# Two-layer gated cross-attention on eight cores: the calls of every engine in another order, 13 idle matmuls left out

## The chip, the cores and the metric

The kernel runs on all 8 NeuronCores of one Trainium2 chip. Each core works on its own half (256 tokens) of one of four sequences and talks to no other core. The metric is the device time of the slowest core, in microseconds (us). Engines are TensorE (PE in the profile; PEld is its weight load), VectorE (DVE), ScalarE (ACT), GpSimd (POOL) and SyncE (SP), which here only issues DMAs.

## The reference, cut to what matters

Two layers, each a cross-attention to a context and an FFN, each added to x through a tanh gate. The second FFN is a mixture of three rank-8 adapters on dense weights; it stands in the last 20 us and is not touched.

```python
def attention(xn, ctx):                   # 16 heads of 16, 512 keys
    q, k, v = xn @ Wq, ctx @ Wk, ctx @ Wv # layer 1 with biases
    probs = softmax(q @ k.T * hd ** -0.5)
    return (probs @ v) @ Wo
def quant_act(x):                         # per token, to 8 bits
    scale = 127.0 / clip(max(abs(x), axis=-1), 1e-5, None)
    return clip(round(x * scale), -128.0, 127.0) / scale
def ffn0(x, w1, w2):                      # weights rounded to -1, 0, 1
    h = gelu(quant_act(x) @ quant_weight(w1).T)
    return quant_act(h) @ quant_weight(w2).T
x = x + tanh(g_xattn[0]) * attention0(layernorm(x), ctx)
x = x + tanh(g_ffn[0]) * ffn0(layernorm(x))
x = x + tanh(g_xattn[1]) * attention1(layernorm(x), ctx)
x = x + tanh(g_ffn[1]) * mixture_ffn(layernorm(x))
```

## The kernel before

**Tiles.** The 256 tokens are two tiles t of 128. The work of one attention layer is four groups N (tile t, half of the heads hh), so N = 0 to 3 in layer 0 and 4 to 7 in layer 1. A group has eight scores for its row maxima (score_for_max(q), q = 8N to 8N+7, L1185), eight scores for exp (score_for_exp(i), L1222, two matmuls each) and four products with the values (times_v(T), L1242, 16 recorded matmuls each).

**Scores with the maximum inside.** key_stack (L1106) and query_stack (L1166) spread the high and low halves of the projected keys and queries over 128 rows, so that one matmul gives a full-precision score. VectorE takes the negated row maximum of every head from PSUM (maximum(q), L753, one 128x512 reduction); transpose_maxima(N) (L1196) turns the eight columns of a group into rows; place_maxima(N, e) copies them into a row of the query stack, on ScalarE (L395) for even and VectorE (L760) for odd heads in layer 0 and on ScalarE for both in layer 1. Only then can score_for_exp of that group start, whose result goes through exp on ScalarE (exp_scores(i), L452). Every score for a maximum uses one of two PSUM banks, so score_for_max(q) waits until maximum(q-2) has read; scores for exp have three banks, and score_for_exp(i) waits for exp i-3.

**After the products.** take_products(N) copies them (ScalarE), transpose_products(N) (L1256) turns them, normalise(N) divides (L767, L769), attention_columns(layer, t, k) (L1295) and output(layer, t) (L1302) project them; residual(k) adds them and takes the statistics (L788 to L794), rstd(k) is GpSimd's power (L254), norm(k) applies it (L799).

**First FFN, once per tile.** quantise(t) (L805 to L815), quantised_columns(t) (L1311), up(t) (L1324), a table load and two Gelus on ScalarE (L399, L492) with a second table load back to exp, hidden_maxima(t) (L821 to L830), round_half(t) on ScalarE (L499) beside hidden_integers(t) on VectorE (L835, L839), hidden_columns(t) (L1338), copies of it on ScalarE (L395) and VectorE (L844), down(t) (L1347). The weights are summed (weight_sums: L477, L856), their mean scale is formed (weight_means L1268, weight_scales L862 to L869), GpSimd rounds them (round_weights L268, integer_weights L275), VectorE clips them (clip_weights L875). Tile 0's result goes through columns(1, 0) (L1131) and project(0) (L1149) to the queries of layer 1; tile 1's goes the same way while group 4's maxima already run.

**What sets the order.** Every engine has a list of calls written out by hand, run in that order; a call begins with waits on semaphores, and what stands behind a waiting call waits too. Nothing reorders them at run time. keep_clock(n, bank) (L1071) issues n idle 128x512 matmuls on zeros into a bank nobody reads; fifteen stand at the very start, 30 in the last part, and three, seven and three between the two attentions. The loads (SyncE and three on ScalarE's queue) are the same in both kernels.

## Time and profile before

| | us |
|---|---|
| median of 3 runs | 151.88 |
| lowest, highest | 151.77, 152.14 |
| the profiled execution's own time | 151.91 |
| its span on the slowest core (core 3) | 150.4 |
| spans of the 8 cores | 149.4 to 150.4 |
| TensorE busy | 136.8 |
| VectorE busy | 93.7 |
| ScalarE busy | 94.0 |
| GpSimd busy | 40.7 |

The granted TensorE clock of the cores was 0.997 to 1.000. Times in the profile count from the first instruction of the core; the span plus 1.5 us is the execution's time. A TensorE instruction's end is modelled and overlaps the next one's start, so its work is best read from start to start.

Along the span: loads, first LayerNorm and projections to 16 us; attention of layer 0 (groups 0 to 3) to about 57; first FFN of tile 0 and the switch to layer 1 to 76; first FFN of tile 1 under the first maxima of group 4 to 90; the rest of attention 1 to 122; its output and the LayerNorm to 130; the second FFN to the end.

### The profile page before, as it was taken

How to read it: one execution, taken by the hardware profiler on the slowest of the kernel's cores; microseconds unless marked ns; L12 is line 12 of the kernel's file. 1: busy time of each engine (PE TensorE's matmuls, PEld its weight loads, DVE VectorE, ACT ScalarE, POOL GpSimd, SP SyncE). 2: the span in 40 equal slices, each digit the busy share in tenths (PEclk: the TensorE clock that was granted, in tenths of full speed). 3: DMA queues.
4: the chain of work that ended last, by engine and by line, in shares of the span. 5: the costliest groups of instructions: out<-in, count | busy, mean ns of one | idle time of the engine just before them, and what ended most of it. 6: DMA issues, size and time to landing. Idle time of an engine off the chain costs nothing.

```text
span 150.4 us, 3859 instructions; the slowest of 8 cores (149.4 to 150.4 us)
## 1 busy us (share of the span) xinstructions
PE 136.8 (91%) x1176; PEld 97.2 (65%) x1176; DVE 93.7 (62%) x207; ACT 94.0 (63%) x184; POOL 40.7 (27%) x54
## 2 busy tenths in 40 slices
PE   5988999899999999889999779989999989999992
PEld 1346578676768764465756449666777845499791
DVE  5505986998998556766657886766680433213752
ACT  2635449697665789946589949796798930123810
POOL 7450000001916910001100079999500100100000
DMA  3949999960000000000000000000000000000002
GB/s 105 214 120 253 319 281 331 314 187 6 0 4 0 0 4 0 2 7 0 0 0 0 0 7 0 0 7 0 4 2 4 0 0 4 0 0 0 0 4 70
DMA packets 3442, 8.45 MB, mean 56 GB/s; under 512 B 768, under 2 KB 1408, under 8 KB 2912
## 3 DMA queue, kind: packets, MB, share of 16 engines
q1 hardware_dynamic: 2848, 7.62, 17.1%
q10 hardware_dynamic: 576, 0.59, 1.6%
q8 instruction: 11, 0.18, 0.5%
q14 instruction: 7, 0.06, 0.1%
HBM read 7.95 MB, written 0.26 MB: 55 GB/s over the span
## 4 chain that ended last, share of the span: by engine, by line
PE 76%; DVE 7%; issue 7%; DMA 4%; ACT 3%; ACTq 0%; DVEq 0%
PE PS L1185 12%; PE PS L1222 11%; PE PS L1242 9%; PE PS L1106 5%; PE PS L1071 4%; DMA wk_s<-wk 4%; PE PS L1652 4%; PE PS L1083 4%; PE PS L1166 3%; PE PS L1196 3%; PE PS L1683 3%; PE PS L1120 2%; PE PS L1302 2%; PE PS L1256 2%; DVE ha L821 2%
## 5 line engine op out<-in xcount | busy, mean ns | idle before, releaser
L753 DVE TENSOR_REDUCE mneg<-PS 128x1 f32<-128x512 f32 x64 | 42.4, 686 | 11.5 <-PE PS L1185 10.4
L452 ACT ACTIVATE prob<-PS 128x512 f32<-128x512 f32 x64 | 34.9, 599 | 8.3 <-PE PS L1222 7.6
L1185 PE MATMUL PS<-KS,QS 128*128 128x512 f32 x64 | 28.4, 464 | 0.6 <-issue 0.2
L1222 PE MATMUL PS<-QS,KS 128*128 128x256 f32 x128 | 24.5, 303 | 1.4 <-ACT QS L395 0.7
L1222 PEld LDWEIGHTS PS<-QS,KS 128*128 128x128 f32 x128 | 19.2, 189 | 6.6 <-issue 5.5
L1242 PE MATMUL PS<-prob,VS 128*32 128x128 f32 x512 | 18.5, 277 | 0.6 <-ACT prob L452 0.5
L1071 PE MATMUL PS<-idle 128*128 128x512 bf16 x58 | 16.0, 420 | 1.9 <-DVE idle L708 1.9
L395 ACT ACTIVATE QS<-PS 64x512 fp32r<-64x512 f32 (+1 forms) x24 | 14.2, 590 | 4.1 <-PE PS L1166 1.9
L1242 PEld LDWEIGHTS PS<-prob,VS 128*32 128x32 f32 x512 | 12.7, 109 | 5.6 <-issue 4.8
L1185 PEld LDWEIGHTS PS<-KS,QS 128*128 128x128 f32 x64 | 11.8, 188 | 5.9 <-issue 5.1
L254 POOL TENSOR_TENSOR rs<-rs,mhalf 128x1 f32<-128x1 f32 x6 | 3.3, 550 | 38.7 <-DVE rs L794 38.7
L433 ACT ACTIVATE KS<-PS,krow 128x512 fp32r<-128x512 f32 x15 | 9.9, 687 | 5.1 <-PE PS L1106 4.8
L1071 PEld LDWEIGHTS PS<-idle 128*128 128x128 bf16 x58 | 5.9, 107 | 9.1 <-issue 5.2
L1106 PE MATMUL PS<-Kp,ksel 128*128 128x512 f32 x32 | 10.3, 413 | 0.1
L1083 PE MATMUL PS<-ctxT_s,wk_s 128*128 128x512 f32 x16 | 8.4, 608 | 1.0 <-DMA wk_s<-wk 1.0
L399 ACT ACT_TABLE_LOAD x5 | 6.4, 1283 | 3.1 <-issue 3.0
L1120 PE MATMUL PS<-wv_s,ctxT_s 128*128 128x256 f32 x32 | 8.1, 381 | 0.0
L318 POOL TENSOR_SCALAR bvr<-ones,bqkv_s 128x128 f32<-128x128 f32 x2 | 0.7, 372 | 24.0 <-DMA bo_s<-bo 24.0
L1120 PEld LDWEIGHTS PS<-wv_s,ctxT_s 128*128 128x128 f32 x32 | 5.8, 189 | 1.2 <-issue 0.5
L1652 PE MATMUL PS<-Qp,W1h 128*128 128x256 f32 x32 | 6.4, 290 | 0.0
L395 ACT ACTIVATE attT<-PS 128x128 f32<-128x128 f32 x8 | 2.1, 278 | 6.9 <-PE PS L1295 6.9
L1106 PEld LDWEIGHTS PS<-Kp,ksel 128*128 128x128 f32 x32 | 5.3, 188 | 1.6 <-issue 0.9
(157 smaller groups left out, 223.8 us busy)
## 6 DMA issues: line engine op xcount, KB each, us to landing
W<-ffn_w SPq DMA_DIRECT2D x2, 1024.0 KB, 15.0
w1f<-ffn_w SPq DMA_DIRECT2D x1, 1024.0 KB, 7.4
w2f<-ffn_w SPq DMA_DIRECT2D x1, 1024.0 KB, 10.1
ctxT_s<-ctxT SPq DMA_DIRECT2D x2, 256.0 KB, 6.6
wv_s<-wv SPq DMA_DIRECT2D x2, 256.0 KB, 6.7
wo_s<-wo SPq DMA_DIRECT2D x2, 256.0 KB, 10.8
BRf<-ranks_out SPq DMA_DIRECT2D x1, 480.0 KB, 16.7
X<-x SPq DMA_DIRECT2D x1, 256.0 KB, 3.1
```

The lines of the kernel that those rows point to most:

```text
L395: A.activation(dst, src, ACT.Copy, **scale).then_inc(s, 1)
L433: A.activation(KS[:, p, :], PS[:, KS_BANKS[layer][p], :], ACT.Identity, bias=krow[:, 0:1]).then_inc(ks_act, 1)
L452: A.activation(probs[T % len(probs)][:, GH * b:GH * (b + 1), :].rearrange("p a t -> p (a t)"), PS[:, S2_BANKS[i % len(S2_BANKS)], :], ACT. ...
L753: V.tensor_reduce(mneg[:, N % 2, j // 2, col:col + 1], PS[:, q % 2, :], AX.X, ALU.max, negate=True).then_inc(s1_read, 1)
L1071: mm(PS[:, bank, 0:cols], idle[:, 0:P], idle[:, 0:cols], start=True, stop=True)
L1083: last = mm(PS[:, K_BANKS[layer][o], :], wk[layer][:, k, o * P:(o + 1) * P], ctxT[:, k, :], start=(k == 0), stop=(k == KT - 1))
L1106: last = mm(PS[:, bank, :], ksel[:, part, b, :], Kp[:, part, o, :], start=(part == 0), stop=(part == 1))
L1120: last = mm(PS[:, V_BANKS[layer][b], t * D:(t + 1) * D], ctxT[:, k, tile * P:(tile + 1) * P], wv[layer][:, k, :], start=(k == 0), stop=(k ...
L1185: mm(PS[:, q % 2, :], QS[:, PIECES * hh + j, tokens(t)], KS[:, p, :], start=True, stop=True).then_inc(s1_full, 1)
L1222: last = mm(PS[:, S2_BANKS[i % len(S2_BANKS)], pp * TQ:(pp + 1) * TQ], KS[:, p, tt * P:(tt + 1) * P], QS[:, 2 * p:2 * p + 2, tokens(t)], s ...
L1242: last = mm(PS[32 * j:32 * j + 32, PVB, a * P:(a + 1) * P], VS[:, tt, PIECES * hh + h, :], probs[T % len(probs)][:, h, :], start=(tt == 0 ...
L1652: mm(hidden(b), w[:, k, b * P:(b + 1) * P], xp[:, k, :], start=(b % 2 == 0 and k == 0 and w is W1h and xp is xTh), stop=False)
```

## The change

Only the lists of calls change; no function does. On TensorE, VectorE, ScalarE and GpSimd the calls of attention 0, of the switch and of attention 1 stand in another order. Of TensorE's 259 calls up to the second FFN 256 are left: keep_clock(3, 6), keep_clock(7, 6) and keep_clock(3, 3), 13 idle matmuls, are gone, and where the seven stood ahead of hidden_columns(1), key_stack(1, 6) and key_stack(1, 7) stand with scores for maxima between. The diff, cut to the places that the text below speaks of:

```diff
@@ gpsimd @@
             value_bias()
+            high_w1(0)
             round_weights(0, 0)
             round_weights(0, 1)
-            high_w1(0)
-            high_w1(1)
             round_weights(1, 0)
+            round_weights(1, 1)
+            scale_bias()
             integer_weights(0, 0)
...
@@ vector @@
             maximum(7)
+            weight_sums(0)
             maximum(8)
             maximum(9)
+            place_maxima(0, 1)
             maximum(10)
-            place_maxima(0, 1)
...
             residual(0)
+            clip_weights(0)
             norm(0)
             quantise(0)
-            clip_weights(0)
-            clip_weights(1)
...
@@ tensor @@
             attention_columns(0, 1, 0)
             transpose_products(3)
-            key_stack(1, 0)
             down(0)
             attention_columns(0, 1, 1)
+            key_stack(1, 0)
             key_stack(1, 1)
-            keep_clock(3, 6)
+            output(0, 1)
             key_stack(1, 2)
-            output(0, 1)
...
             score_for_max(36)
             score_for_max(37)
+            key_stack(1, 5)
+            score_for_max(38)
             values(1, 1, 0)
             values(1, 1, 1)
-            keep_clock(7, 6)
+            score_for_max(39)
+            key_stack(1, 6)
+            score_for_max(40)
+            key_stack(1, 7)
             hidden_columns(1)
-            score_for_max(38)
-            key_stack(1, 7)
-            score_for_max(39)
+            transpose_maxima(4)
+            score_for_max(41)
+            score_for_max(42)
             down(1)
-            transpose_maxima(4)
-            score_for_max(40)
-            score_for_max(41)
-            keep_clock(3, 3)
+            score_for_max(43)
             score_for_exp(32)
...
             times_v(25)
+            output(1, 0)
+            score_for_exp(56)
+            score_for_exp(57)
             times_v(26)
             times_v(27)
-            score_for_exp(56)
-            score_for_exp(57)
             score_for_exp(58)
-            output(1, 0)
```

What the lists come to is shown at three places. TensorE in the first group of attention 0, from a key stack (L1106) to the first scores for exp (L1222), before:

```order
L1106 MATMUL PS<-Kp,ksel 128x512 x4
L1185 MATMUL PS<-KS,QS 128x512
L1196 MATMUL PS<-ident_s,mneg 128x128 x4
L1185 MATMUL PS<-KS,QS 128x512
L1120 MATMUL PS<-wv0_s,ctxT_s 128x256 x2
L1185 MATMUL PS<-KS,QS 128x512
L1222 MATMUL PS<-QS,KS 128x256 x4
```

and after:

```order
L1106 MATMUL PS<-Kp,ksel 128x512 x4
L1185 MATMUL PS<-KS,QS 128x512 x2
L1196 MATMUL PS<-ident_s,mneg 128x128 x4
L1120 MATMUL PS<-wv0_s,ctxT_s 128x256 x2
L1185 MATMUL PS<-KS,QS 128x512 x2
L1120 MATMUL PS<-wv0_s,ctxT_s 128x256 x2
L1222 MATMUL PS<-QS,KS 128x256 x2
```

The transposes of the maxima (L1196) now have two value projections (L1120) and two scores behind them before the scores for exp, where one projection and two scores stood.

TensorE in the second tile's first FFN, from up(1) (L1324) over hidden_columns(1) (L1338) to the first scores for exp of layer 1 (L1222), before:

```order
L1324 MATMUL PS<-w1i,xqT 128x512 x4
L1185 MATMUL PS<-KS,QS 128x512 x2
L1120 MATMUL PS<-wv1_s,ctxT_s 128x256 x4
L1071 MATMUL PS<-idle 128x512 x7
L1338 MATMUL PS<-identb,hq 128x128 x8
L1185 MATMUL PS<-KS,QS 128x512
L1106 MATMUL PS<-Kp,ksel 128x512 x2
L1185 MATMUL PS<-KS,QS 128x512
L1347 MATMUL PS<-w2i,hqT 128x256 x8
L1196 MATMUL PS<-ident_s,mneg 128x128 x4
L1185 MATMUL PS<-KS,QS 128x512 x2
L1071 MATMUL PS<-idle 128x512 x3
```

and after:

```order
L1120 MATMUL PS<-wv1_s,ctxT_s 128x256 x4
L1185 MATMUL PS<-KS,QS 128x512
L1106 MATMUL PS<-Kp,ksel 128x512 x2
L1185 MATMUL PS<-KS,QS 128x512
L1106 MATMUL PS<-Kp,ksel 128x512 x2
L1338 MATMUL PS<-identb,hq 128x128 x8
L1196 MATMUL PS<-ident_s,mneg 128x128 x4
L1185 MATMUL PS<-KS,QS 128x512 x2
L1347 MATMUL PS<-w2i,hqT 128x256 x8
L1185 MATMUL PS<-KS,QS 128x512
L1222 MATMUL PS<-QS,KS 128x256 x6
```

Both groups of idle matmuls (L1071) are gone, two key stacks and two scores stand in their place, and the transposes of group 4's maxima (L1196) stand ahead of down(1) (L1347).

VectorE at the same place, from the scale of the hidden values (L828, L830) over their rounding (L835) and integers (L839) to the copy for down(1) (L844), as one piece of the difference:

```order
 L828 RECIPROCAL hsc<-hm 128x1
 L830 TENSOR_SCALAR gs2<-hm,wcol 128x1
+L753 TENSOR_REDUCE mneg<-PS 128x1
 L835 TENSOR_SCALAR hid0<-hid0,hsc 128x512
 L839 TENSOR_SCALAR hq<-hid0 128x512 x2
-L753 TENSOR_REDUCE mneg<-PS 128x1
+L753 TENSOR_REDUCE mneg<-PS 128x1 x2
 L844 COPY hqT<-PS 128x512
```

One maximum (L753) stands ahead of the rounding, and two instead of one ahead of the copy.

## Rows read from the trace of the kernel before

**Rows 1.** Busy us and instruction count by engine in stretches; then granted clock, DMA share, GB/s.

```profile
57.00:66.00 9.00, 7.69 (x92) 4.23 (x91) 5.96 (x16) 8.35 (x14) 0.00 (x0) 1.00 0.00 1
76.00:90.00 14.00, 12.25 (x64) 7.25 (x62) 10.81 (x23) 11.39 (x19) 2.65 (x4) 1.00 0.01 2
```

**Rows 2.** Timeline, TensorE, 26 to 62 us: start, us, instruction, idle before and its releaser.

```profile
28.00 0.71 PE L1222 MATMUL PS<-QS,KS 128*128 128x256 f32 x4 [0.57 <-DVE QS L760]
...
44.64 0.71 PE L1222 MATMUL PS<-QS,KS 128*128 128x256 f32 x4
...
50.66 0.63 PE L1196 MATMUL PS<-ident_s,mneg 128*128 128x128 f32 x4
```

**Rows 3.** Timeline, VectorE, 14 to 60 us.

```profile
16.80 2.10 DVE L753 TENSOR_REDUCE mneg<-PS 128x1 f32<-128x512 f32 x3
...
26.84 0.70 DVE L760 CAST QS<-PS 1x512 fp32r<-1x512 f32 x1
...
30.50 1.29 DVE L753 TENSOR_REDUCE mneg<-PS 128x1 f32<-128x512 f32 x2
31.71 0.68 DVE L856 TENSOR_REDUCE wsum<-w2f 128x1 f32<-128x512 f32 x1
32.30 1.28 DVE L753 TENSOR_REDUCE mneg<-PS 128x1 f32<-128x512 f32 x2
...
48.91 1.28 DVE L753 TENSOR_REDUCE mneg<-PS 128x1 f32<-128x512 f32 x2
```

**Rows 4.** Timeline, TensorE, 0 to 25 us: the idle matmuls at the start.

```profile
1.87 6.33 PE L1071 MATMUL PS<-idle 128*128 128x512 bf16 x15 [1.87 <-DVE idle L708]
```

**Rows 5.** Timeline, TensorE, 62 to 100 us.

```profile
67.95 0.82 PE L1071 MATMUL PS<-idle 128*128 128x512 bf16 x3
...
82.35 1.67 PE L1071 MATMUL PS<-idle 128*128 128x512 bf16 x7
84.71 0.89 PE L1338 MATMUL PS<-identb,hq 128*128 128x128 bf16 x8 [0.69 <-DVE hq L839]
...
87.88 0.63 PE L1196 MATMUL PS<-ident_s,mneg 128*128 128x128 f32 x4 [0.30 <-issue]
...
88.87 0.82 PE L1071 MATMUL PS<-idle 128*128 128x512 bf16 x3
90.16 1.02 PE L1222 MATMUL PS<-QS,KS 128*128 128x256 f32 x6 [0.48 <-ACT QS L395]
```

**Rows 6.** Timeline, VectorE, 48 to 91 us: bias sum, clipping, norms, the hidden values' chain, residual(3).

```profile
48.58 0.42 DVE L881 TENSOR_TENSOR bo_s<-PS,bo_s 128x256 f32<-128x256 f32 x1
...
57.12 0.69 DVE L875 TENSOR_SCALAR w1i<-w1i 128x2048 bf16<-128x2048 bf16 x1
...
69.94 0.41 DVE L799 TENSOR_SCALAR xn<-X,mv,rs 128x256 f32<-128x256 f32 x1 [0.80 <-POOL rs L254]
...
81.37 1.28 DVE L821 TENSOR_REDUCE ha<-hid 128x1 f32<-128x512 f32 x2
...
84.14 0.93 DVE L839 TENSOR_SCALAR hq<-hid 128x512 bf16<-128x512 f32 x2
...
87.69 0.48 DVE L788 SCALAR_TENSOR_TENSOR X<-PS,gs,X 128x256 f32<-128x256 f32 x1 [0.27 <-PE PS L1347]
...
90.05 0.51 DVE L799 TENSOR_SCALAR xn<-X,mv,rs 128x256 f32<-128x256 f32 x1
```

**Rows 7.** Timeline, GpSimd: integer weights of w1, the first rstd, scale_bias.

```profile
47.56 2.05 POOL L275 TENSOR_SCALAR w1i<-w1f 128x1024 bf16<-128x1024 f32 x2
...
54.22 0.55 POOL L254 TENSOR_TENSOR rs<-rs,mhalf 128x1 f32<-128x1 f32 x1 [1.30 <-DVE rs L794]
...
89.94 0.48 POOL L324 TENSOR_SCALAR bo_s<-bo_s,tg 128x256 f32<-128x256 f32 x1
```

**Rows 8.** Timeline, ScalarE: the table load ahead of the Gelus, the placings of group 4.

```profile
58.12 1.28 ACT L399 ACT_TABLE_LOAD   x1
...
88.60 1.21 ACT L395 ACTIVATE QS<-PS 1x512 fp32r<-1x512 f32 x2 [1.43 <-PE PS L1196]
```

## What the change is predicted to do

> **What bounds the kernel now.** The shares of the page are averages over stages with different limits, so I read the table by stages first. It shows two stages in which TensorE has room: the switch between the layers (7.69 busy of 9.00 us) and the stage in which the second tile goes through the first FFN (12.25 of 14.00) [rows 1], and of the latter's busy time some is idle matmuls: seven, 1.67 us, and three, 0.82 us [rows 5]. Elsewhere TensorE looks full, but its ends are modelled, so I read its timeline for start times instead: the first scores for exp start at 28.00 after an idle time that a VectorE copy ended, the third group's at 44.64, and the fourth transposes of maxima at 50.66 [rows 2]. Those three starts are the milestones of the first attention. What TensorE waits for between them is the two-bank ring of the row maxima: score_for_max(q) needs maximum(q-2), so VectorE paces it.
>
> **First stretch, up to the layer switch.** VectorE takes 1.21 us for two maxima (30.50 to 31.71) and 0.59 us for a weight sum (31.71 to 32.30); a placing of maxima is busy for 0.70 us [rows 3]. From its first maximum at 16.80 to the end of the last of the first 32 (48.91+1.28 = 50.19) are 33.4 us [rows 3]. Its work there, at those prices: 32 maxima x 0.605 = 19.4; four weight sums 2.4; three placings and two query stacks, 5 x 0.70 = 3.5; one low half of the keys, two scale chains, two normalisations and one bias sum, which I estimate together at 3.5, some six times a weight sum. Sum 28.8, so VectorE loses 4.6 us to waits. The new order moves the first transposes of maxima ahead of score_for_max(10) and of two value projections, puts weight_sums(0) where VectorE waited and takes a placing ahead of maximum(10). Following the queues with these durations I get the first scores for exp at 27.0 instead of 28.00; the third's at 42.7 instead of 44.64; the fourth transposes at 48.2 instead of 50.66. VectorE then still loses about half of that. ScalarE follows: two of the exps that were queued behind its wait for the second attention transpose now stand ahead of it. I take **-2.3 us** for this stretch. Bounds: 0 (the waits merely move) and -3.4 (my walk without any extra latency at the hand-overs).
>
> What hides behind it: GpSimd now does scale_bias ahead of the four integer_weights, so these wait for the bias sum, which ended at 48.58+0.42 = 49.00 [rows 6]; 0.48 and 4 x 1.02 us of queued work follow (47.56: 2.05 for two) [rows 7], so rstd(0) can start 4.6 us behind the bias sum. Before, it started 5.2 us behind it, at 54.22 [rows 7]. The cover is 0.6 us; if it is gone, every further tenth of lead stays unused, which caps this stretch and is in its bounds. high_w1(0) now runs ahead of round_weights, in time in which GpSimd waited. clip_weights(0) (0.69 us) stands where VectorE waits 0.80 us for rstd [rows 6]: nothing, with 0.1 us to spare.
>
> Of that placement a row says that a normalisation beside busy GpSimd took 0.51 instead of 0.41 us [rows 6], so I count 0.1 us at most. The Trainium skill, "GPSIMD Engine Reference", section "1. Specifications", says that GpSimd shares its SBUF interfaces with VectorE and contends with its two-port instructions; by that rule the clipping and the rstd could run one behind the other, which would make the sum 0.7 us worse, and no row shows this pair.
>
> **Between the switches.** The three idle matmuls at 67.95 stand beside VectorE's chain of the first tile and ahead of a key stack that waits for a ScalarE copy [rows 5]: 0 us for them. down(0) goes ahead of key_stack(1,0), worth 0.45 us on the chain to the first tile's queries; it reappears in the next term.
>
> **Second stretch, 76 to 90 us.** The seven idle matmuls themselves cost nothing: TensorE waits for hq behind them until 84.71 [rows 5], and hq's first half is ready near 84.62 (start 84.14, two in 0.93) [rows 6]. What follows costs: hidden_columns(1) to 85.60, then scores, a key stack, down(1), and only then the transposes of maxima at 87.88, ScalarE's two placings 88.60 to 89.81, three more idle matmuls beside them, and the exps' scores at 90.16 [rows 5, 8]. The new order has the maxima 37 to 39 read earlier and puts the transposes right behind hidden_columns(1), before down(1). The walk: query_stack(5) is 0.8 us earlier (0.45 from down(0), the rest from a key stack moved out of its way), the Gelu as well; the quantising chain takes 2.77 us from hidden_maxima to the first hq (81.37 to 84.14) [rows 6], now with two maxima more ahead or inside, 1.25 us, so hidden_columns(1) starts at 84.55, a mere 0.15 earlier. VectorE reads maximum(39) till 85.7, the transposes start at 85.8, ScalarE has two key stacks ahead of the hqT copy (85.9 to 86.5), and places the maxima till 87.7. TensorE's first scores after a wake-up came 0.35 us behind the placing (89.81 to 90.16) [rows 5, 8], so 88.05. That is 2.1 us, and two scores for maxima more are already done then, 2 x 0.24 = 0.5 us by the second of two that lie together: 2.6. The price: down(1) at 86.8, residual(3) 88.05 against 87.69, norm(3) 90.9 against 90.05 [rows 6]. TensorE has 8.9 us of other scores and products for the 9.1 us until query stack 6's copies, so I count 0.2. **-2.4 us**. From 90 us on both kernels have the same TensorE work at like gaps, and columns(2,0) and output(1,0) go earlier near the end, 0.2 to 0.3 us on the last tile: **-0.2 us**. Bounds of this part: -1.2 (the two moves are late by another 0.7 each) and -3.3.
>
> **Sum.** -2.3 - 2.4 - 0.2 = -4.9 us against the profiled execution's own 151.91 (span 150.4 plus 1.5 around it), which is the median of 151.88 within 0.03. Forecast **147.0 us**. The calls that only change places among scores and products cost nothing by themselves: the same matmuls run.
>
> **The rivals.**
> 1. *Only one stretch pays.* The first stretch's lead is lost at the layer switch, where the next step is a latency chain (transposes, output, residual, quantise, table load at 58.12 [rows 8]), or the exps' lead is lost because tile two's later norm(3) comes out at query stack 6. For it: the cover there is 0.2 us, GpSimd's 0.5. Against: output(0,0) itself moves with the transposes. -2.5: 149.4 us.
> 2. *The gain is larger*, since my walk charges each hand-over and keeps later gaps as they are: 3.2 and 3.0 and 0.3, 145.4 us.
> 3. *The waits change places and nothing else*: the maxima ring is as tight before as after, and tile two's chain gives back what the exps win. 151.9 us.
> 4. *Slower, by the clock.* The granted clock was 1.00 in both switch stages [rows 1] while idle matmuls filled gaps there. At the start the clock is at its lower level: fifteen idle ones take 6.33 us where seven later ones take 1.67 [rows 4, 5], 3.58 for fifteen; recovering once costs 2.75 us. If the clock falls in both switch stages, 5.5 - 4.9 = +0.6, 152.5 us, and any longer stay adds as much again as it lasts; it decides as soon as both stages lie below 1.00. Against: the gap that the seven idle ones filled now holds two key stacks and two scores, and TensorE's own idle time in these stages shrinks. The Trainium skill, "TensorE: Matmul & The Clock Gate", section "HAM oscillation — how this bites in real kernels", says that waits between matmuls let the gate fall back to the lower level; by this rule leaving out thirteen matmuls is a risk, and at an unchanged 1.00 the sum stays as above.
>
> **How the numbers follow.** Forecast (both stretches pay, 145.9 to 148.4) 0.52; rival 1 0.27; rival 2 0.08; rival 3 0.05; rival 4 0.06; another slower way, such as a semaphore met late in every group, 0.02. Faster by over 0.3% (about what a measurement of this kernel can tell): 0.52 + 0.27 + 0.08 = 0.87; within 0.3%: 0.05; slower: 0.08. The range takes in forecast and rivals 1 and 2 with their own spread: 145.0 to 150.0 us.
>
> **What would show it.** First stretch: first and third group's L1222 near 27.0 and 42.7, fourth transposes near 48.2, table load near 55.5 instead of 58.12. Second: counted from the table load, the scores for exp follow 2.1 us sooner than before; L1196 stands between L1338 and L1347. VectorE's idle time before maxima (L753) falls by about 2 us. Wrong would be: first milestones unmoved; a granted clock below 1.00 after 57 us; rstd(0) starting right at the end of GpSimd's weights; or a new TensorE wait of over 0.5 us before query stack 6.

## The result: 1.9 us faster, less than half of the forecast

| | before | after |
|---|---|---|
| median, lowest to highest, us | 152.01 (151.77 to 152.39), 4 runs | 150.14 (149.93 to 150.36), 4 runs |
| ratio, 95% interval | | 0.9872 (0.985 to 0.9894) |
| span on the slowest core, spans of the cores | 150.4, 149.4 to 150.4 | 148.3, 147.2 to 148.3 |
| granted clock of the cores, profiled execution | 0.997 to 1.000 | 0.997 to 1.000 |
| busy TensorE, VectorE, ScalarE, GpSimd | 136.8, 93.7, 94.0, 40.7 | 135.7, 93.5, 93.8, 41.1 |

The forecast was 147.0 us, with a range of 145.0 to 150.0: the direction held, the size did not, and 150.14 lies just above the range. Executions in the slower state of a whole die, such as 5 of 113 of the kernel before, are left out of all medians, ratios and counts below.

To see where the time went, cores have to be compared from a common start, since the loads let the first query stack start up to 1 us apart. On core 3 this is the first row of each fence. Timeline of the changed kernel, TensorE, core 3, in the columns of [rows 2] (the third row is the start of the exps, the fourth and fifth answer to the second and third row of [rows 2]):

```profile
12.70 0.72 PE L1166 MATMUL PS<-Qp,qsel 128*128 128x256 f32 x4 [0.57 <-DVE Qp L715]
...
25.77 0.52 PE L1222 MATMUL PS<-QS,KS 128*128 128x256 f32 x2
...
42.57 0.95 PE L1222 MATMUL PS<-QS,KS 128*128 128x256 f32 x6
...
48.26 0.63 PE L1196 MATMUL PS<-ident_s,mneg 128*128 128x128 f32 x4
...
82.82 0.63 PE L1338 MATMUL PS<-identb,hq 128*128 128x128 bf16 x8
83.99 0.63 PE L1196 MATMUL PS<-ident_s,mneg 128*128 128x128 f32 x4 [0.53 <-DVE mneg L753]
...
84.92 1.05 PE L1347 MATMUL PS<-w2i,hqT 128*128 128x256 bf16 x8
...
86.27 1.00 PE L1222 MATMUL PS<-QS,KS 128*128 128x256 f32 x6
...
93.54 0.74 PE L1166 MATMUL PS<-Qp,qsel 128*128 128x256 f32 x4
...
126.16 0.41 PE L1131 MATMUL PS<-ident_s,xn 128*128 128x128 f32 x2
```

The same view of the kernel before, with the rows that [rows 2] and [rows 5] don't have:

```profile
13.74 0.71 PE L1166 MATMUL PS<-Qp,qsel 128*128 128x256 f32 x4 [0.60 <-DVE Qp L715]
...
95.38 0.63 PE L1166 MATMUL PS<-Qp,qsel 128*128 128x256 f32 x4
...
129.16 0.41 PE L1131 MATMUL PS<-ident_s,xn 128*128 128x128 f32 x2
```

From the first row to the last these are 115.42 us before (129.16 - 13.74) and 113.46 after (126.16 - 12.70): 1.96 us less, the measured 1.9. What stands behind columns(2,1), the second FFN, is the same in both.

Counted in this way, from query_stack(0), each call's start in a kernel is compared with its start in the kernel before. The table has medians over the cores whose rows are complete (six of eight in nearly every trace); for e8 and e13 further down these are cores whose clock held, and the end comes 1.0 to 4.1 us later on the other four. It is the measure used from here on, because the traces of one kernel agree in it to about 0.1 us, while timed medians carry the loads' spread as well.

| start against before, us | fourth transposes | hidden_columns(0) | query_stack(4) | hidden_columns(1) | first scores for exp, layer 1 | query_stack(6) | last columns(2,1) | query_stack(6) to the end |
|---|---|---|---|---|---|---|---|---|
| before | 0 | 0 | 0 | 0 | 0 | 0 | 0 | 33.78 |
| after | -1.34 | -1.68 | -1.67 | -0.83 | -2.82 | -0.78 | -1.96 | 32.61 |

Three things can be read. The first attention gave 1.34 us at the fourth transposes and 1.68 at the first tile's hidden columns, which then last up to the switch. Half of that is lost at hidden_columns(1). And the exps of layer 1 do start 2.8 us sooner, yet query_stack(6), the second tile's first queries, only 0.78; from there to the end 1.17 us more are saved.

The waits tell why the first part is small. Waits of VectorE for a score from 15.5 to 50 us, core 0 (columns: who waits, for whom, us in total, times, longest). Before:

```profile
DVE mneg L753 <- PE PS L1185: 2.9, 7, 0.6
```

After:

```profile
DVE mneg L753 <- PE PS L1185: 1.2, 4, 0.5
```

All cores read the same within 0.2 us. Busy time by engine from the start of the first maximum to the end of the 32nd, core 3, in the columns of [rows 1] (the third figure behind the length is VectorE's busy time). Before, then after:

```profile
16.80:50.19 33.39, 31.74 (x293) 24.52 (x295) 29.26 (x54) 23.45 (x47) 8.70 (x10) 1.00 0.49 147
```

```profile
15.76:47.80 32.04, 31.65 (x298) 23.92 (x297) 29.33 (x54) 23.25 (x45) 7.36 (x9) 1.00 0.48 144
```

VectorE was idle for 4.1 us (33.39 - 29.26), near the 4.6 of the prediction. But only some 2.9 us of it were waits for a score; the rest is made of pauses too short to be listed as waits. Of the waits 1.2 us are left. Their fall, 1.7 us, came out as 1.35 us of shorter stretch, mostly because the short pauses grew.

VectorE of the changed kernel in the second stretch, core 0, answers to the later part of [rows 6]:

```profile
78.53 1.29 DVE L753 TENSOR_REDUCE mneg<-PS 128x1 f32<-128x512 f32 x2 [0.46 <-PE PS L1185]
79.74 1.27 DVE L821 TENSOR_REDUCE ha<-hid 128x1 f32<-128x512 f32 x2
...
81.87 0.68 DVE L753 TENSOR_REDUCE mneg<-PS 128x1 f32<-128x512 f32 x1
82.47 0.48 DVE L835 TENSOR_SCALAR hid<-hid,hsc 128x512 f32<-128x512 f32 x1
83.05 0.76 DVE L839 TENSOR_SCALAR hq<-hid 128x512 bf16<-128x512 f32 x2
...
93.54 0.61 DVE L717 SCALAR_TENSOR_TENSOR Qp<-PS,bqkv_s,Qp 128x128 fp32r<-128x128 f32 x2 [1.15 <-ACT Qp L406]
97.67 2.70 DVE L753 TENSOR_REDUCE mneg<-PS 128x1 f32<-128x512 f32 x4 [3.52 <-PE PS L1185]
```

One maximum stands ahead of the hidden maxima, one between their scale and the rounding. And at the end VectorE waits 3.52 us for the first score against query stack 6: the chain of the second tile, not the maxima, is late there.

### The profile page after: what moved, and what is told of

The parts are those of the page before. It is cut to its first block, busy times and chain, and to the rows that moved or that the text cites. A ratio compares the mean times of both kernels' runs of the same rounds, so it can differ in the third digit from the quotient of the medians.

```text
span 148.3 us, 3830 instructions; the slowest of 8 cores (147.2 to 148.3 us)
## 1 busy us (share of the span) xinstructions
PE 135.7 (91%) x1160; PEld 96.0 (65%) x1163; DVE 93.5 (63%) x207; ACT 93.8 (63%) x184; POOL 41.1 (28%) x54
## 4 chain that ended last, share of the span: by engine, by line
PE 76%; issue 6%; DVE 6%; DMA 4%; ACT 4%; POOL 1%; ACTq 0%; DVEq 0%; POOLq 0%
PE PS L1185 12%; PE PS L1222 12%; PE PS L1242 10%; DMA wk_s<-wk 4%; PE PS L1649 4%; PE PS L1071 4%; PE PS L1083 4%; PE PS L1120 3%; PE PS L1196 3%; PE PS L1166 3%; PE PS L1680 3%; PE PS L1106 2%; PE PS L1256 2%; PE PS L1302 2%; DVE mneg L753 2%
## 5 line engine op out<-in xcount | busy, mean ns | idle before, releaser
L753 DVE TENSOR_REDUCE mneg<-PS 128x1 f32<-128x512 f32 x64 | 41.9, 687 | 9.3 <-PE PS L1185 7.8
L1185 PE MATMUL PS<-KS,QS 128*128 128x512 f32 x64 | 26.3, 444 | 1.3 <-DVE mneg L753 0.6
L1222 PE MATMUL PS<-QS,KS 128*128 128x256 f32 x128 | 26.1, 310 | 0.1
L1222 PEld LDWEIGHTS PS<-QS,KS 128*128 128x128 f32 x128 | 19.5, 189 | 5.0 <-issue 4.1
L1071 PE MATMUL PS<-idle 128*128 128x512 bf16 x44 | 12.8, 441 | 2.0 <-DVE idle L708 1.9
L1106 PE MATMUL PS<-Kp,ksel 128*128 128x512 f32 x32 | 10.1, 413 | 0.0
L1071 PEld LDWEIGHTS PS<-idle 128*128 128x128 bf16 x45 | 4.8, 110 | 7.9 <-issue 5.1
L1120 PE MATMUL PS<-wv_s,ctxT_s 128*128 128x256 f32 x32 | 8.0, 379 | 0.0
L1166 PE MATMUL PS<-Qp,qsel 128*128 128x256 f32 x32 | 5.5, 295 | 1.0 <-DVE Qp L715 0.6
L1120 PEld LDWEIGHTS PS<-wv_s,ctxT_s 128*128 128x128 f32 x32 | 5.7, 189 | 0.8
L1106 PEld LDWEIGHTS PS<-Kp,ksel 128*128 128x128 f32 x32 | 5.3, 188 | 1.3 <-issue 0.6
```

The costliest lines, as they stand in the source:

```text
L753: V.tensor_reduce(mneg[:, N % 2, j // 2, col:col + 1], PS[:, q % 2, :], AX.X, ALU.max, negate=True).then_inc(s1_read, 1)
L1071: mm(PS[:, bank, 0:cols], idle[:, 0:P], idle[:, 0:cols], start=True, stop=True)
L1106: last = mm(PS[:, bank, :], ksel[:, part, b, :], Kp[:, part, o, :], start=(part == 0), stop=(part == 1))
L1120: last = mm(PS[:, V_BANKS[layer][b], t * D:(t + 1) * D], ctxT[:, k, tile * P:(tile + 1) * P], wv[layer][:, k, :], start=(k == 0), stop=(k ...
L1166: last = mm(dst, qsel[:, part, 2 * k + b, :], Qp[:, part, :, tokens(t)], start=(part == 0), stop=(part == 1))
L1185: mm(PS[:, q % 2, :], QS[:, PIECES * hh + j, tokens(t)], KS[:, p, :], start=True, stop=True).then_inc(s1_full, 1)
```

## The experiments

Theories at the start: **both stretches add up** (the forecast's sum), against **the second tile's chain is the limit** (down(1), residual(3), norm(3), columns(1,1), project(1), query_stack(6)), with idle matmuls that take TensorE's time or not as a side question. All runs in one table; "clock" is the number of the profiled run's cores with a mean granted clock below 0.995.

| run | median us | ratio to before, 95% | fourth transposes | hidden_columns(1) | first exps, layer 1 | query_stack(6) | columns(2,1) | query_stack(6) to end | clock |
|---|---|---|---|---|---|---|---|---|---|
| after | 150.14 | 0.9872 (0.985, 0.9894) | -1.34 | -0.83 | -2.82 | -0.78 | -1.96 | 32.61 | 0 |
| e1 first part new | 151.44 | 0.995 (0.9933, 0.9967) | -1.34 | -1.15 | -1.08 | -0.73 | -0.71 | 33.82 | 0 |
| e2 second part new | 152.04 | 0.9997 (0.9977, 1.0017) | 0.00 | +0.62 | -1.35 | +0.60 | -0.50 | 32.68 | 0 |
| e3 idle ones back | 151.91 | 1.0 (0.9975, 1.0025) | -1.35 | +0.89 | -1.43 | +0.72 | -0.41 | 32.65 | 0 |
| e4 clipping later | 150.45 | 0.9885 (0.985, 0.9921) | -1.36 | -0.99 | -2.98 | -0.95 | -2.12 | 32.61 | 0 |
| e5 exps late | 150.47 | 0.9917 (0.989, 0.9945) | -1.37 | -0.87 | -2.32 | -0.28 | -1.47 | 32.60 | 0 |
| e6 norm(3) late | 151.38 | 0.9963 (0.9945, 0.9982) | -1.39 | -0.88 | -2.88 | +0.18 | -1.17 | 32.43 | 0 |
| e7 old, no idle ones | 153.00 | 1.006 (1.0037, 1.0084) | -0.03 | -0.01 | +0.37 | +0.37 | +0.54 | 33.94 | 4 |
| e8 chain first | 156.16 | 1.0246 (1.0213, 1.0278) | -1.36 | -0.85 | +0.48 | +2.47 | +1.31 | 32.63 | 4 |
| e9 TensorE load, new | 150.62 | 0.99 (0.9867, 0.9933) | -0.92 | -0.39 | -2.39 | -0.41 | -1.56 | 32.63 | 1 |
| e10 TensorE load, old | 152.48 | 1.0024 (1.0009, 1.004) | +0.71 | +0.53 | +0.53 | +0.52 | +0.53 | 33.80 | 0 |
| e11 down(1) first | 151.79 | 0.9974 (0.995, 0.9998) | -1.34 | -0.83 | -2.82 | +0.33 | -0.84 | 32.61 | 0 |
| e12 further moves | 152.19 | 1.0023 (0.9994, 1.0052) | -1.37 | +0.09 | -2.34 | +1.15 | -0.02 | 32.63 | 0 |
| e13 four calls behind | 154.60 | 1.0174 (1.0146, 1.0203) | -1.36 | -0.84 | -2.84 | -0.98 | +1.47 | 36.22 | 4 |
| e14 VectorE load, new | 151.91 | 0.9993 (0.9972, 1.0015) | -0.20 | +0.31 | -1.68 | +0.59 | -0.80 | 32.39 | 2 |
| e15 VectorE load, old | 152.47 | 1.003 (1.0016, 1.0045) | +0.11 | +0.12 | +0.12 | +0.11 | +0.11 | 33.79 | 0 |
| e16 chain, stacks kept | 152.71 | 1.0047 (1.0035, 1.006) | -1.35 | -0.84 | -2.54 | +1.71 | +0.53 | 32.59 | 0 |
| e17 idle for stacks | 151.66 | 0.9983 (0.997, 0.9996) | -1.34 | -0.82 | -1.41 | +0.56 | -0.61 | 32.62 | 0 |
| e18 gap open | 151.78 | 0.999 (0.9964, 1.0015) | -1.33 | -0.83 | -1.41 | +0.57 | -0.62 | 32.62 | 1 |

### Each part alone

e1 has the new lists up to transpose_products(3) and the old ones behind, with the thirteen idle matmuls in their old places; e2 has the old lists first and the new ones behind, without the thirteen. Their joints on TensorE, - being the changed kernel:

```diff
 # e1, behind transpose_products(3): as in the kernel before
-            project(0)
-            key_stack(1, 3)
+            key_stack(1, 3)
+            keep_clock(3, 6)
...
+            keep_clock(7, 6)
             hidden_columns(1)
...
 # e2: the other half, up to transpose_products(3) as before
```

> The new order on all engines up to the transposes of group 3's products, the old order behind it, with the thirteen idle matmuls in their old places. By the theory that the two kernels' traces suggest (leads counted from the first query stack, where the runs already differ by 0.6 us for reasons of loading): the first stretch is worth 1.6 us and the tail nothing, so 150.3 to 150.7 us against 152.0. By the recorded prediction's split, 2.3 us, 149.7. If the layer switch swallowed the lead (rival 1), 151.5 or more.

> The old order up to the transposes of group 3's products, the new one behind it, without the thirteen idle matmuls. By the traces' leads the new order behind the switch keeps only 0.3 us of what it gains at the scores for exp 32: 151.4 to 151.8 us against 152.0. By the recorded prediction the second stretch and the tail are worth 2.6 us, 149.4.

The first part alone brought 0.71 us at the end, the second alone 0.50; both together 1.96. So the two don't add up, and neither stretch pays in full by itself. The timed gains are 0.6 and 0.0 us: e1's 151.44 lies next to the 151.5 that were expected if the switch swallows the lead, and e2's 152.04 is later than both of its expectations. In e1 a lead of 1.34 at the fourth transposes ends as 0.73 at query_stack(6): on the old order behind it a part is lost again. In e2 hidden_columns(1) is 0.62 us later than before, since the maxima moved ahead of the hidden values have no lead to live on, and yet the stretch behind query_stack(6) is 1.1 us shorter.

### The idle matmuls and the key stacks

e3 puts the thirteen back into the new order.

```diff
+            keep_clock(3, 6)
             key_stack(1, 2)
...
+            keep_clock(7, 6)
             hidden_columns(1)
...
+            keep_clock(3, 3)
             score_for_exp(32)
```

> The new order with the thirteen idle matmuls put back: three ahead of key_stack(1, 2), seven ahead of hidden_columns(1), three ahead of score_for_exp(32). Theory of cover: the seven now stand where TensorE has only some 0.6 us to spare, so hidden_columns(1) comes up to 1 us later and the end 0.5 to 1.5 us later than the changed kernel, 150.7 to 151.6. If the granted clock had suffered from their absence, it would come back to 1.00 and the kernel would be faster; the trace shows 0.997 to 1.000 without them, so I expect no such gain.

hidden_columns(1) came 1.72 us later than in the changed kernel and the end 1.55: nearly the whole gain is gone. Both are more than was expected (up to 1 us and up to 1.5), and the timed 151.91 lies above the expected 151.6. In its TensorE timeline, core 0, the idle ones no longer stand beside a wait:

```profile
82.34 0.63 PE L1106 MATMUL PS<-Kp,ksel 128*128 128x512 f32 x2
83.03 1.46 PE L1071 MATMUL PS<-idle 128*128 128x512 bf16 x6
84.33 0.61 PE L1338 MATMUL PS<-identb,hq 128*128 128x128 bf16 x8
```

Before, the same call waited 0.69 us behind its seven idle ones [rows 5]; here it follows them at once.

e7 takes the thirteen out of the kernel before and changes nothing else.

```diff
-            keep_clock(3, 6)
...
-            keep_clock(7, 6)
             hidden_columns(1)
...
-            keep_clock(3, 3)
             score_for_exp(32)
```

> The kernel before with only the 3 + 7 + 3 idle matmuls left out, every other call in its old place. The prediction's step (idle matmuls cost nothing there, they stand beside waits): 151.8 to 152.1 us, down to 151.7 by the last three, which run beside the placings. The other theory: they cost in the old order as in the new one, where putting them back took the whole gain of 1.8 us: 150.3 to 151.0 us. If leaving them out lets the clock fall: above 152.5 us, with a granted clock under 0.98 between 64 and 90 us.

It is slower by 0.6%, as expected for the case that the clock falls (above 152.5 us); its figures in the table are medians over cores of both kinds. On core 3, where the clock stayed at 1.000, hidden_columns(1) and down(1) start as before: 84.72 and 86.56 against 84.71 and 86.55. So the idle ones take nothing from the old order. On cores 1, 2 and 6 the clock fell ahead of down(1), on core 4 at about its start. TensorE of e7 on core 1, then core 1's and core 3's stretch of 84 to 88 us (busy by engine, then granted clock):

```profile
84.66 1.09 PE L1338 MATMUL PS<-identb,hq 128*128 128x128 bf16 x8 [2.20 <-DVE hq L839]
...
87.36 1.64 PE L1347 MATMUL PS<-w2i,hqT 128*128 128x256 bf16 x8
```

```profile
84.00:88.00 4.00, 3.22 (x15) 2.23 (x16) 2.91 (x6) 2.93 (x5) 0.70 (x1) 0.64 0.02 4
```

```profile
84.00:88.00 4.00, 2.86 (x21) 2.00 (x22) 3.50 (x8) 2.99 (x5) 1.45 (x2) 1.00 0.02 6
```

A mean of 0.64 is a stretch that ran mostly at the lower level, 1.2 of 2.4 GHz. TensorE had been idle for 2.20 us ahead of it; down(1) then took 1.64 us, and 1.03 on core 3, where the clock held. From query_stack(0) to the end cores 3, 5 and 7 took 115.5 to 115.6 us, cores 1, 2 and 4 took 116.3 to 116.7: some 1 us each, and in each of e7's six runs three to seven of the eight cores were below 0.995. The Trainium skill, "TensorE: Matmul & The Clock Gate", section "HAM oscillation — how this bites in real kernels", says that waits between matmuls let the gate fall back; this trace agrees, at about 1 us for one fall.

e17 takes back only the swap: the two key stacks behind hidden_columns(1), seven idle ones in the gap. e18 is the same with the gap open.

```diff
 # e17; e18 without the + keep_clock
-            key_stack(1, 6)
+            keep_clock(7, 6)
             score_for_max(40)
-            key_stack(1, 7)
             hidden_columns(1)
+            key_stack(1, 6)
             transpose_maxima(4)
             score_for_max(41)
+            key_stack(1, 7)
```

> The changed kernel with the two key stacks behind hidden_columns(1) and seven idle matmuls in the gap in their place (ScalarE's copy of the hidden columns goes ahead of its two key stacks). The two stacks (0.47 us each on TensorE) and ScalarE's copies of them (0.6 us each) now lie behind hidden_columns(1), on the way to down(1) and to the placings. Theory H (the stacks are worth their own time and keep the clock as the idle ones do): granted clock 1.00 in every stretch, query_stack(6) 0.5 to 1.0 us later than in the changed kernel, the whole 150.7 to 151.3 us. If idle matmuls serve as well: within 0.3 us of the changed kernel.

> The same kernel without the seven idle matmuls, so that the gap ahead of hidden_columns(1) stays open. If the gap costs the clock, as in the kernel before without its idle matmuls (four cores at 0.64 to 0.69 between 84 and 88 us): clock below 1.00 between 83 and 92 us on several cores, 0.8 to 2 us longer than with the idle ones. If the clock holds: the same as with them, within 0.3 us.

e17 ends 1.35 us later than the changed kernel (-0.61 against -1.96): the swap alone is worth that much of the change's 1.96, since two stacks and ScalarE's copies of them come off the way to down(1) and to the placings. Theory H has its mechanism; the price, expected at 0.5 to 1.0 us at query_stack(6), was 1.34, and the timed 151.66 lies above the expected 151.3. Leaving the gap open (e18) cost nothing on the cores that kept their clock. On core 0 the clock fell (0.59 from 84 to 88 us), and the end came 1.0 us later there. Its gaps are 0.89 and 0.55 us, shorter than e7's 2.20. Timed, the two are level (151.66 and 151.78).

**The clock in all executions.** The profiled execution of the changed kernel kept its clock, but the others count as well. The table counts the executions that have a core with a mean granted clock below 0.995:

| kernels | executions | with such a core |
|---|---|---|
| old second part with its idle matmuls (before, e1, e10, e15) | 137 | 0 |
| old second part without them (e7) | 6 | 6 |
| new second part with longer waits in it (e8, e13) | 9 | 9 |
| new second part, all others | 109 | 41 |
| of these 109: changed kernel, e3, e17, e18 | 4, 10, 10, 10 | 1, 4, 4, 5 |

So the new order of the second part loses the clock on a core in about two executions of five, with the idle matmuls (e3, e17) as without them (e18). In the old order the idle ones held it. Where it falls can be seen in three of these profiles: e18's right behind hidden_columns(1), and e9's on core 1 and e14's on cores 5 and 7 at down(0), close to the place that the three idle ones had. TensorE of e9, core 1, then its stretch of 64 to 68 us:

```profile
61.84 0.65 PE L1242 MATMUL PS<-prob,VS 128*32 128x128 f32 x16 [0.73 <-ACT prob L452]
...
64.40 1.84 PE L1347 MATMUL PS<-w2i,hqT 128*128 128x256 bf16 x8 [0.15 <-issue]
```

```profile
64.00:68.00 4.00, 3.85 (x16) 2.87 (x16) 2.29 (x7) 1.19 (x4) 0.00 (x0) 0.57 0.01 2
```

One fall costs its core some 1 us. It shows in the timed figures where that core is the slowest: e11's five executions without a fall took 151.1 to 151.5 us, the five with one 152.1 to 152.3. This is a part of the difference between timed medians and the table's starts, and a reason to go by the starts. Why the new order falls more often is open.

### What sets the pace of the first attention

The theories: TensorE is full there now (C), or VectorE sets the pace (D, later G). Four kernels add work to one engine in each order.

```diff
 # e9 (new order) and e10 (old)
-                for pp in range(2):
+                for pp in (0, 1, 0, 1) if 8 <= i < 12 else (0, 1):
 # e14 (new order) and e15 (old), VectorE's list
+            extra_maximum(0)
             maximum(10)
...
+            extra_maximum(1)
             maximum(20)
```

> The changed kernel with the two matmuls of each of the scores for exp 8 to 11 issued twice (the second time over the first result), which adds some 0.9 to 1.0 us of TensorE work between 34 and 37 us. Theory C (in the new order TensorE is nearly full from 32 to 50 us, so the rest of VectorE's waits could not be turned into time): output(0,0) comes 0.6 to 0.9 us later than in the changed kernel, and the whole 150.7 to 151.0 us. Theory D (VectorE's ring of maxima still sets the pace there, and TensorE has room): output(0,0) at most 0.2 us later, the whole 150.1 to 150.3 us.

> The kernel before with the same four scores for exp issued twice. Theory C: the old order still has gaps of 0.1 to 0.4 us in TensorE's row between 32 and 50 us, about 1 us in sum, so output(0,0) comes 0.2 to 0.5 us later and the whole 152.2 to 152.5 us, less than in the new order. If TensorE is as full in the old order as in the new one: 0.8 us or more, 152.8 us.

> The changed kernel with two extra reductions over 128x512 on VectorE (0.6 us each), ahead of maximum(10) and maximum(20), 1.2 us in sum. Theory G (in the first attention VectorE has 1.2 us of waits left in the new order against 2.85 before, so it now sets the pace): the fourth transposes of maxima come 0.8 to 1.2 us later than in the changed kernel, the whole 150.8 to 151.2 us. If the waits take the additions up: 0.3 us or less.

> The kernel before with the same two reductions ahead of the same two maxima. Theory G: its waits (0.57 us ahead of maximum(10) among them) take a part up; the fourth transposes come 0.2 to 0.7 us later than in the kernel before, the whole 152.2 to 152.7 us. If VectorE is as much the bound in the old order as in the new: 0.8 to 1.2 us, 152.9 to 153.2 us.

| at the fourth transposes | old order | new order |
|---|---|---|
| some 0.94 us more on TensorE | +0.71 (e10) | +0.42 (e9: -0.92 against -1.34) |
| 1.2 us more on VectorE | +0.11 (e15) | +1.14 (e14: -0.20 against -1.34) |

This refutes theory C: added TensorE work cost less in the new order than in the old. Theory C also had the old order wrong (0.2 to 0.5 us expected, 0.71 found). Theory D had at most 0.2 us for the new one, where 0.42 was found, so its "TensorE has room" was too strong. VectorE's added work vanished in its waits in the old order and came out nearly whole in the new one. The pace has passed from TensorE's row of calls, with VectorE waiting in it, mainly to VectorE itself; 0.42 of 0.94 us is still not nothing. Each load stood at one place (scores 8 to 11, maxima 10 and 20), so the prices hold for these places. That is theory G, which erred only on the old order (0.2 to 0.7 us expected, 0.11 found). The rows say it as well: e14's VectorE waits from 15.5 to 50 us on core 0 are down to

```profile
DVE mneg L754 <- PE PS L1193: 0.8, 2, 0.5
```

(the line numbers of e14 are shifted by its added function). The timed e15 is 0.5 us above before where its trace has 0.1; what makes the rest is open.

### The clipping beside the rstd

```diff
 # e4, VectorE's list
-            clip_weights(0)
             norm(0)
...
             quantise(0)
+            clip_weights(0)
```

> The changed kernel with clip_weights(0) behind quantise(0) again, as before the change. In the changed kernel rstd(0) took 0.90 instead of 0.55 us beside this clipping, and norm(0) waits for it. Theory of the shared interface: rstd(0) is back at 0.55 us and norm(0) 0.35 us earlier, and if the layer switch is a latency chain the end is 0.35 us earlier, 149.8. Rival: up(0) then waits for the clipping, which ends 0.7 us behind the quantising, and the 0.35 us are given back, 150.1.

The changed kernel, core 0, GpSimd, then VectorE:

```profile
52.50 0.90 POOL L254 TENSOR_TENSOR rs<-rs,mhalf 128x1 f32<-128x1 f32 x1 [0.45 <-DVE rs L794]
```

```profile
52.30 0.69 DVE L875 TENSOR_SCALAR w1i<-w1i 128x2048 bf16<-128x2048 bf16 x1
53.51 0.41 DVE L799 TENSOR_SCALAR xn<-X,mv,rs 128x256 f32<-128x256 f32 x1 [0.51 <-POOL rs L254]
```

And e4, GpSimd and VectorE:

```profile
52.53 0.55 POOL L254 TENSOR_TENSOR rs<-rs,mhalf 128x1 f32<-128x1 f32 x1 [0.43 <-DVE rs L794]
```

```profile
53.19 0.41 DVE L799 TENSOR_SCALAR xn<-X,mv,rs 128x256 f32<-128x256 f32 x1 [0.81 <-POOL rs L254]
```

The rstd takes 0.90 us beside the clipping and 0.55 without it, as before [rows 7], and the normalisation comes 0.3 us sooner (53.19 against 53.51, with both rstds starting within 0.03). Of this 0.17 us is left at query_stack(6) and 0.16 at the end. The timed medians (150.45 and 150.14) can't tell the two.

### The second tile's chain

e5 delays the exps, e6 the chain.

```diff
 # e5, ScalarE: two 128x512 copies
+            extra_copies()
             place_maxima(4, 0)
 # e6, VectorE: two 128x512 reductions
+            extra_maxima()
             norm(3)
```

> The changed kernel with two extra copies of 128x512 on ScalarE (some 0.5 us each by the exps' time) ahead of the fifth group's placings of row maxima, so that the exps of layer 1 begin about 1.0 us later and nothing of the second tile's FFN is touched. Theory A: the exps' lead of 2.8 us was worth little, since the second tile's chain (down(1), residual, norm(3), columns(1,1), project(1), query stack 6, first scores for maxima against it) is only 0.8 to 1.0 us earlier than before and sets the end; then most of this delay is taken up by slack: 150.3 to 150.6 us. Theory B: the exps themselves set the end in layer 1, and the missing gain went elsewhere: 151.0 to 151.3 us.

> The changed kernel with two extra reductions over 128x512 on VectorE (0.6 us each) right ahead of norm(3), so that the second tile's queries come about 1.2 us later and the start of the exps stays where it is. Theory A (the second tile's chain sets the end): 151.0 to 151.4 us. Theory B (the exps set it, the chain has slack): 150.1 to 150.5 us, with the scores against query stack 6 later and the last scores for exp unmoved.

The chain's 1.2 us came out as 0.96 at query_stack(6) and 0.79 at the end, timed 1.2 us; the exps' 1.0 us as 0.50 and 0.49, timed 0.3. Both timed medians (151.38 and 150.47) fall where theory A has them. It is no clean cut, though: e5 also made query_stack(6) later, by as much as it made the end, because ScalarE's copies for it stand in the same row.

Then four tries to bring the chain forward, all from the changed kernel.

```diff
 # e8: TensorE; VectorE: maxima 37, 38 one step later, hidden_columns(1) ahead of 39; ScalarE: it first
             score_for_max(39)
+            hidden_columns(1)
             key_stack(1, 6)
             score_for_max(40)
-            key_stack(1, 7)
-            hidden_columns(1)
             transpose_maxima(4)
+            down(1)
             score_for_max(41)
+            key_stack(1, 7)
             score_for_max(42)
-            down(1)
 # e11: TensorE; VectorE has residual(3) ahead of maximum(41), norm(3) behind maximum(42);
 # columns(1,1) and project(1) go earlier, score_for_max(43) later
             transpose_maxima(4)
+            down(1)
             score_for_max(41)
             score_for_max(42)
-            down(1)
 # e12: e11; round_half(1) ahead of key_stack(1,5), clip_weights(0) behind quantise(0); on VectorE
-            maximum(38)
             hidden_integers(1)
+            maximum(38)
 # e16: e11's moves and some more, maximum(38) as in e12, hidden_columns(1) ahead of maximum(40),
 # and on TensorE
             key_stack(1, 7)
             hidden_columns(1)
+            score_for_max(40)
```

> The changed kernel with the second tile's FFN chain first: on VectorE one of the two maxima that stand ahead of the hidden maxima goes behind them and the next behind the integers, the copy of the hidden columns ahead of two maxima; on ScalarE its copy of them ahead of two key stacks; on TensorE down(1) ahead of two scores, the hidden transposes ahead of one. Theory A (the chain sets the end): hidden_columns(1) about 0.6 us and norm(3) about 1.0 us earlier, the exps some 0.5 us later than in the changed kernel, end 149.2 to 149.8 us. Theory B (the exps set it): 150.4 to 150.8 us.

> The changed kernel with down(1) right behind the fourth group's transposes (ahead of two scores for maxima), residual(3) on VectorE ahead of maximum(41), norm(3) behind maximum(42), columns(1,1) ahead of score_for_exp(36) and project(1) ahead of score_for_exp(39); the key stacks and scores that fill TensorE's gap before hidden_columns(1) stay. Theory A (the second tile's chain sets the end): norm(3) and query stack 6 0.5 to 0.8 us earlier, 149.4 to 149.8 us. Theory B (the exps set it): 150.1 to 150.5 us. If the clock falls as it did with the chain further ahead: above 151 us with a granted clock below 1.00 between 84 and 92 us.

> The same with three further moves: maximum(38) behind the hidden integers and ScalarE's rounding of the second half ahead of key stack (1,5), so that the hidden transposes start some 0.4 us earlier; and the first clipping of weights behind the first tile's quantising. Theory A: another 0.2 to 0.5 us off, 149.0 to 149.5 us. If the earlier hidden columns are taken by score_for_max(40), which stands ahead of them and waits for maximum(38): as the run without these moves, within 0.2 us.

> The changed kernel with the second tile's chain ahead, but with both key stacks still in TensorE's gap: maximum(38) behind the hidden integers, hidden_columns(1) ahead of score_for_max(40) and on VectorE ahead of maximum(40), down(1) right behind the transposes, residual(3) ahead of maximum(41), norm(3) behind maximum(42), columns(1,1) and project(1) some calls earlier on TensorE and ScalarE. Theory A and E together (the end follows query_stack(6) one to one, at 32.6 us): hidden_columns(1) about 0.5 us and query_stack(6) 0.6 to 1.2 us earlier, the whole 149.0 to 149.6 us. If the calls that stood in VectorE's and TensorE's gaps now stand in their way, as in the two tries before: query_stack(6) no earlier, 150.2 us or more, and by the end's distance from query_stack(6) again 32.6 us. If the clock falls: above 151 us with a granted clock below 1.00 between 82 and 92 us.

All four runs missed: query_stack(6) came 3.25, 1.11, 1.93 and 2.49 us later than in the changed kernel instead of sooner. In e11 residual(3) waits 1.29 us for down(1) at the head of VectorE's row, with maximum(41) and (42) behind it; TensorE then meets its next scores late, and columns(1,1) and project(1) with them. VectorE of e11, core 4:

```profile
86.48 0.48 DVE L788 SCALAR_TENSOR_TENSOR X<-PS,gs,X 128x256 f32<-128x256 f32 x1 [1.29 <-PE PS L1347]
```

In e12, score_for_max(40), which stands ahead of hidden_columns(1), waits for the moved maximum(38): hidden_columns(1) 0.92 us later. In e16 hidden_columns(1) is no earlier either (-0.84), and maxima 41 to 47 stand behind residual(3), which waits 1.17 us. In e8 gaps opened ahead of hidden_columns(1), the first scores for exp come 3.3 us later than in the changed kernel, and the clock fell on four cores of the profiled execution, the slowest of its six (0.55 from 84 to 92 us on core 5). The 3.25 us are those of the other four cores, so the order alone costs them; where the clock fell it was 4.3 to 7.4 us.

e13 puts back the four TensorE calls that the new order has ahead of query_stack(6) and the old one behind it, and with them the placings of these maxima on ScalarE; VectorE's project(1) goes ahead of maximum(47).

```diff
             project(1)
-            transpose_maxima(5)
-            times_v(17)
-            times_v(18)
             query_stack(6)
+            score_for_max(47)
+            times_v(17)
+            times_v(18)
+            transpose_maxima(5)
             score_for_exp(40)
```

> The changed kernel with four TensorE calls put back behind query_stack(6), where the kernel before has them: score_for_max(47), times_v(17), times_v(18) and the sixth group's transposes, 1.5 us of TensorE work, and with them the placings of these maxima on ScalarE. Theory E (the exps' lead is worth just what it brings ahead of the second tile's queries, since from query_stack(6) to the end TensorE has no room: 33.8 us in the kernel before and 32.6 us in every run with the new order behind it): the stretch from query_stack(6) to the last columns(2,1) is 33.6 to 33.9 us again, query_stack(6) comes 0 to 0.4 us earlier, the whole 150.9 to 151.4 us. Theory F (the shorter stretch came from the order further behind, not from these calls): it stays at 32.6 us and the whole at 149.8 to 150.3 us.

query_stack(6) came 0.20 us earlier, as expected, but the stretch behind it took 36.22 us, not 33.8. TensorE's timeline of e13, core 1:

```profile
94.42 0.71 PE L1166 MATMUL PS<-Qp,qsel 128*128 128x256 f32 x4 [1.58 <-DVE Qp L717]
...
96.63 0.63 PE L1196 MATMUL PS<-ident_s,mneg 128*128 128x128 f32 x4 [0.26 <-issue]
98.80 0.71 PE L1222 MATMUL PS<-QS,KS 128*128 128x256 f32 x4 [1.55 <-ACT QS L395]
```

TensorE waits 1.58 us for the queries with nothing in their shade; this wait lies ahead of query_stack(6). Then it waits 1.55 us for the placings, because in this order score_for_exp(40) stands right behind the transposes. Theory F (the shorter stretch has nothing to do with these calls) is refuted. Theory E is right that they fill TensorE's wait for the queries. Its price is short by some 2.4 us, of which the second wait is 1.55 and the rest is not traced to one place. The clock is no part of it: the 36.22 us are those of the four cores on which it held, and the four others took 37.2 to 37.3. It is no pure undoing.

What the calls are worth in the two kernels themselves can be read from the stretch between query_stack(6) and the last columns(2,1), core 3, busy time by engine as in [rows 1]. Before, then after:

```profile
95.38:129.16 33.78, 32.13 (x372) 22.45 (x371) 17.38 (x38) 22.75 (x45) 13.05 (x12) 1.00 0.01 2
```

```profile
93.54:126.16 32.62, 31.56 (x338) 21.21 (x335) 15.92 (x35) 21.30 (x43) 15.83 (x13) 1.00 0.01 2
```

TensorE has 0.57 us less work there and 0.59 us less idle time. The work is that of the calls moved ahead; the idle time can also come from the order further behind, which e13 leaves new, so the four calls' share of the 1.17 is not separated.

**The law that came out.** In the eleven runs with the new order behind query_stack(6), unchanged from there on and without work added ahead of norm(3) or to VectorE (after, e2 to e5, e9, e11, e12, e16 to e18), the time from query_stack(6) to the end is 32.6 to 32.7 us (32.63 in e8 too, its clock notwithstanding); with the old order it is 33.8 (before, e1, e10, e15; 33.9 in e7, without the idle ones). The start of the exps varies by 1.6 us among them and does not appear in it. So the end follows query_stack(6), and the new order behind it is worth 1.17.

## Why the prediction was wrong

- **Bottleneck reading, first stretch** ("VectorE paces it"; "VectorE loses 4.6 us to waits" and then "still loses about half"). The milestone of the first exps held: -1.17 against -1.0. The later ones did not: -1.01 at the third group against -1.9, -1.34 at the fourth transposes against -2.5. The term -2.3 came out at -1.34 there and -1.67 at the switch. The sum of VectorE's work, 28.8 us, was near (29.26 busy). The step that failed was to take all of the idle time for waits that the order can remove: 2.9 us were waits for scores, 1.2 are left, and the short pauses grew. The waits stood in the profile to be read. And the old order's pace was TensorE's row (e10 +0.71 of 0.94, e15 +0.11 of 1.2); VectorE mainly sets it only now (e14).
- **Cover of GpSimd, 0.6 us.** It held: rstd(0) waited 0.45 us for VectorE, not for the weights.
- **Clipping beside rstd, "0.1 us at most".** Too low: 0.35 us on the rstd, 0.16 at the end (e4). The Trainium skill, "GPSIMD Engine Reference", section "1. Specifications", says that GpSimd and VectorE contend for their shared SBUF interfaces; this trace agrees, with 0.35 us lost on the rstd, which began when the clipping had 0.49 us left to run. The 0.7 us of the prediction were the clipping's whole length.
- **down(0) ahead of key_stack(1,0), 0.45 us to query_stack(5) and the Gelu.** It did not arrive: the lead is 1.68 at hidden_columns(0) and 1.67 at query_stack(4), and smaller behind.
- **Idle matmuls "themselves cost nothing"**. In the old order true, on cores whose clock held (e7). But as a statement on the change it hid what matters: the place that they held is worth 1.35 us to two key stacks (e17), and in the old order they held up the clock (e7).
- **hidden_columns(1) 0.15 us earlier within the stretch**: it lost 0.84 of the lead. The 1.25 us for two maxima were priced rightly; the 0.8 us that were to pay for them did not come.
- **"TensorE has 8.9 us of other work for the 9.1 until query stack 6", so 0.2 us.** The step that cost most. Counted from the switch the exps come 1.15 us sooner (-2.82 against -1.67; forecast 2.1 and two maxima), but query_stack(6) comes later by 0.89 (-0.78 against -1.67). The work that is ahead fills TensorE's wait for the queries, and the stretch behind them is 1.17 us shorter, in part by it. So the stretch and the tail together gave 0.29 us, not 2.6. Rival 1 named this very place, with 2.5 us for the whole; the change's 1.96 lies nearest to it.
- **Rival 4, the clock.** Its mechanism is real: it decides e7. In the changed kernel it was no cause of the miss, since the profiled clock stayed at 0.997 or more and only one core of one of its four timed executions fell (0.989; 150.36 us). But the reason given against it, that the stacks fill the gap, is too simple: kernels with the new second part lose the clock on a core in 41 of 109 executions, with and without something in the gap.

Sum of the misses at the end of the table: the first stretch 0.6, the rest 2.3, of the 2.9 us between -4.9 and -1.96.

## What to carry to other kernels

Take an engine's slack from the profile's own list of waits, not by subtracting its work from the span; and before crediting a lead, follow the other chain that the same later calls wait for, since a lead is worth only what it moves ahead of that chain's end. Where a tuned order has fillers beside a wait, ask which real work could stand there (1.35 us here) and what the gap costs if it stays open (a fall of the clock, about 1 us). Look for the fall in all executions and on all cores: one good profile does not show it. An edit by hand that puts a waiting call ahead of others in one engine's row must be walked through all rows: four such edits, each meant to bring query_stack(6) forward, made it 1.1 to 3.3 us late.

## What the runs showed of the hardware beyond expectation

- GpSimd's 128x1 power took 0.90 us beside VectorE's 128x2048 bf16 clipping and 0.55 us without.
- A VectorE normalisation of 128x256 took 0.79 us while GpSimd ran an add of the same size (0.73 us), and 0.41 us on the same core where GpSimd was idle, at 89.76 us. The changed kernel, core 0, VectorE and GpSimd:

```profile
70.78 0.79 DVE L799 TENSOR_SCALAR xn<-X,mv,rs 128x256 f32<-128x256 f32 x1 [0.80 <-POOL rs L254]
```

```profile
70.69 0.73 POOL L331 TENSOR_TENSOR xn<-X,bo_s 128x256 f32<-128x256 f32 x1
```

- After the same 2.20 us of idle time the clock fell on four cores of e7 and not on the four others, in one execution of one program. In e9 and e14 it fell on one and two cores behind idle times of no more than 0.74 us, where the same idle times left the other cores at full clock.
